# Expert stage of a routed feed-forward layer: loop body of VectorE turned by one step, row buffers freed by the transposes, silu ahead of the scaling

## The edit

On ScalarE, silu of slot s now comes before the scaling of the rows of slot s-1 instead of after it, except at the first slot of each turn of the loop, where the scaling of the last slot is still done at the end of the turn before. On VectorE the copy of the transposed rows moves from the end of the body to its beginning; the order of its instructions stays the same and only the place of the loop's jump in it differs. GpSimd's gathers wait until the rows are transposed (`tx_full`) and no longer until the transposed rows are copied (`tx_taken`).

```diff
@@ ScalarE
+                def silu(n, s):
+                    act.wait_ge(gate_ready, s + 1)
+                    A.activation(sil[:], gc[:], ACT.Silu).then_inc(silu_ready, 1)
+
+                def scale_rows(n, s):
+                    act.wait_ge(y_full, s + 1 + W_SEED)
+                    act.wait_ge(sent, s + 1)
+                    act.wait_ge(share_ready, s + 1)
+                    A.activation(ys[n][:], yb[n % 2][:], ACT.Copy, scale=share[:, n:n + 1]).then_inc(y_ready, 1)
+
                         for n in range(UN):
                             s = it * UN + n
-                            act.wait_ge(gate_ready, s + 1)
-                            A.activation(sil[:], gc[:], ACT.Silu).then_inc(silu_ready, 1)
+                            silu(n, s)
+                            if n > 0:
+                                scale_rows(n - 1, s - 1)
                             act.wait_ge(ta_full, s + 1)
                             A.copy(actT[:].rearrange("p c t -> p (c t)"), ta[:, 0:FF]).then_inc(ta_taken, 1)
-                            act.wait_ge(y_full, s + 1 + W_SEED)
-                            act.wait_ge(sent, s + 1)
-                            act.wait_ge(share_ready, s + 1)
-                            A.activation(ys[n][:], yb[n % 2][:], ACT.Copy, scale=share[:, n:n + 1]).then_inc(y_ready, 1)
+                        scale_rows(UN - 1, it * UN + UN - 1)
@@ VectorE
                 take_rows(0, 1)
-                take_rows(1, 2)
                 with dve.Fori(0, ITERS) as it:
                     with used(dve, it):
                         for n in range(UN):
                             s = it * UN + n
+                            take_rows(n + 1, s + 2)
                             dve.wait_ge(gu_full, s + 1)
...
                             V.tensor_tensor(act_[:], sil[:], uc[:], ALU.mult).then_inc(act_ready, 1)
-                            take_rows(n + 2, s + 3)
@@ GpSimd, twice before the loop and once in it
-                            pool.wait_ge(tx_taken, s + 3 + TX_SEED)
+                            pool.wait_ge(tx_full, s + 3)
```

More of the change, by code:

```diff
@@ L1614, in _ @@
                 take_share(0, 0)
-                pool.wait_ge(tx_taken, 1 + TX_SEED)
+                pool.wait_ge(tx_full, 1)
                 pool.wait_ge(share_ready, 1)
@@ L1620, in _ @@
                 take_rows_index(0, 0)
-                pool.wait_ge(tx_taken, 2 + TX_SEED)
+                pool.wait_ge(tx_full, 2)
                 pool.wait_ge(share_ready, 2)
```

## What the kernel has to compute

```python
scores = jnp.sqrt(jax.nn.softplus(flat @ router_w.T))        # 32 experts
_, idx = jax.lax.top_k(scores + expert_bias, 4)
# probs[token, expert] = the normalised score for the 4 chosen experts, else 0
def body(acc, xs):
    wg, wu, wd, p = xs                                       # 256x512, 256x512, 512x256
    g = jnp.clip(flat @ wg.T, -7, 7); u = jnp.clip(flat @ wu.T, -7, 7)
    return acc + p[:, None] * ((silu(g) * u) @ wd.T), None
out, _ = jax.lax.scan(body, zeros, (gate_w, up_w, down_w, probs.T))
out = out + shared_expert(flat)
```

## The kernel as it stood

| | before |
|---|---|
| time, median of 3 runs | 1299.3 us (1299.2 to 1302.98) |
| profiled execution, its own time | 1303.85 us |
| span in the profile | 1302.1 us |
| granted TensorE clock, mean over the span | 0.937 |
| TensorE busy, whole span | 1030.0 us (79%) |
| VectorE / ScalarE / GpSimd busy | 620.5 / 387.9 / 387.3 us |
| TensorE busy in 850 to 1250 us | 98.13, 98.02, 97.80, 98.14 of each 100 us, granted clock 1.00 |
| VectorE, ScalarE, GpSimd busy in 950 to 1050 us | 29.76, 22.29, 50.77 us |
| busy share of the DMA engines, 950 to 1050 us | 0.76 |

### Its profile

One profiled execution on the slowest core, in us unless ns is written; L12 is line 12 of the kernel. 1 busy time (PEld: TensorE's weight loads), 2 busy tenths in 40 slices (PEclk: granted clock), 3 DMA queues, 4 the chain that ended last, 5 costly groups with the idle time before them and its releaser, 6 DMA issues. The chain is left out here.

```text
span 1302.1 us, 23031 instructions
## 1 busy us (share of the span) xinstructions
PE 1030.0 (79%) x5394; PEld 628.8 (48%) x5395; DVE 620.5 (48%) x1669; ACT 387.9 (30%) x1060; POOL 387.3 (30%) x554
## 2 busy tenths in 40 slices
PE   0534448888858888775899769999999999999994
PEld 0334446667637676663344424444444444444441
DVE  8999926545534455445698512232232223223221
ACT  2211125554525545544202202222222222222221
POOL 0000021221202212201003634544544545555443
PEclk9867669999979999997999979999999999999997
DMA  4033310000000000002005145777587787766683
GB/s 162 13 84 67 66 33 2 2 1 2 2 3 2 2 2 1 2 1 74 1 1 203 65 158 117 205 183 185 139 233 227 173 246 178 202 178 138 140 273 70
DMA packets 51195, 124.70 MB, mean 96 GB/s; under 512 B 21665, under 2 KB 22689, under 8 KB 46385
## 3 DMA queue, kind: packets, MB, share of 16 engines
q0 software_dynamic: 19296, 47.10, 18.7%
q1 hardware_dynamic: 31824, 76.69, 16.9%
HBM read 176.41 MB, written 35.44 MB: 163 GB/s over the span
## 5 line engine op out<-in xcount | busy, mean ns | idle before, releaser
L1507 PE MATMUL ex_gu<-ex_wt,ex_xT 128*128 x680 | 324.5, 600 | 17.0 <-DVE ex_uc L1586 8.5
L1507 PEld LDWEIGHTS ex_gu<-ex_wt,ex_xT 128*128 128x128 f32 x680 | 121.9, 192 | 147.7 <-issue 147.7
L1634 POOL DMA_INDIRECT out_dram<-ex_ys,ex_sidx x84 | 134.0, 1596 | 183.7 <-ACT ex_ys L1566 111.3
L1574 DVE COPY ex_xT<-ex_tx 128x512 f32<-128x512 f32 x86 | 59.5, 692 | 252.5 <-PE ex_tx L1498 252.5
L1544 PE MATMUL ex_y<-ex_wt,ex_actT 128*128 x336 | 158.1, 593 | 0.0
L1566 ACT ACTIVATE ex_ys<-ex_y,ex_share 128x512 f32<-128x512 f32 x84 | 57.8, 688 | 294.3 <-PE ex_y L1544 290.8
L638 ACT ACTIVATE at_pg<-at_watt,at_nmax 128x129 f32<-128x129 f32 (+1 forms) x256 | 113.7, 446 | 66.0 <-DVE at_nmax L754 66.0
L754 DVE CUSTOM_DVE_ANT_0 at_watt<-at_S,at_mask 128x129 f32<-128x129 f32 (+1 forms) x256 | 80.6, 355 | 73.3 <-PE at_S L513 69.5
L1601 POOL DMA_INDIRECT ex_xg<-x_rows,ex_gidx x90 | 90.6, 1007 | 73.8 <-POOL ex_gidx L1598 71.7
L328 PE MATMUL ssm_ps<-ssm_v,ssm_q 64*64 64x64 f32 x1024 | 48.5, 280 | 63.3 <-DVEq L288 63.3
L1589 DVE TENSOR_TENSOR ex_act<-ex_sil,ex_uc 128x256 f32<-128x256 f32 x84 | 36.2, 431 | 116.0 <-ACT ex_sil L1560 116.0
(11 more groups left out here) (307 smaller groups left out, 1875.3 us busy)
## 6 DMA issues: line engine op xcount, KB each, us to landing
ex_wt<-in_wexp_dram SPq DMA_DIRECT2D x89, 1536.0 KB
x_rows<-rt_xa SPq DMA_DIRECT2D x16, 272.0 KB
ssm_rows<-ssm_c SPq DMA_DIRECT2D x8, 512.0 KB, 3.8
H<-ssm_rows SPq DMA_DIRECT2D x16, 256.0 KB, 4.0
out_dram<-H SPq DMA_DIRECT2D x16, 256.0 KB
at_watt<-in_watt_dram SPq DMA_DIRECT2D x1, 1536.0 KB, 8.5
ex_xg<-x_rows,ex_gidx POOLq DMA_INDIRECT x90, 3.8
out_dram<-ex_ys,ex_sidx POOLq DMA_INDIRECT x84, 4.9
```

The costliest lines, as they stand in the source:

```text
L1507: last = M(gu[n % 2][:], xT[n % 2][:, kc, :], wt[:, bass.ds(base + kc * 2 * FF, 2 * FF)], start=(kc == 0), stop=(kc == KC - 1))
L1574: V.tensor_copy(xT[n % 2][:].rearrange("p k t -> p (k t)"), tx[:]).then_inc(tx_taken, 1)
L1634: P.indirect_dma_start(T["acc"], bass.IndirectOffsetOnAxis(ap=sidx[n][:], axis=0), ys[n][:], None, compute_op=ALU.add).then_inc(scattered[ ...
```

## Expected

The prediction took TensorE to bound the expert stage, busy 98 of every 100 us. Its one counted saving, 63 slots x 0.18 us = 11.3 us, gave 1299.3 - 11.3 = 1288 us, range 1282 to 1297 us.

## On the chip

About level: a run takes 0.49% less time than it did.

The changed kernel takes 1293.16 us at the median of 11 runs (1291.46 to 1299.56), beside 1299.3 us (11 runs, 1296.95 to 1306.28) for the kernel before: ratio 0.9951, 95% interval 0.993 to 0.9971. By the ratio that is 6.4 us less, with an interval of 3.8 to 9.1 us.

What follows compares the result with a forecast made beforehand.

Steps and rivals of the forecast that it cites:

- The saving of 0.18 us a slot, in three slots of four (11.3 us): TensorE between first half of `gu` and transposes: silu first removes 0.15 us wait, plus 0.03 us; 63 slots, 11.3 us.
- The 0.03 us: At TensorE's transposes: 0.03 us a slot put beside the 0.15 us wait, for transposes whose weights are loaded ahead.
- No gain from VectorE's moved jump and GpSimd's earlier gathers: VectorE's jump moves to where VectorE is idle, GpSimd's earlier gathers feed buffers already full: nothing counted for either.
- The gap at a turn, taken as TensorE's own jump and left as it is: TensorE at a loop turn: gap without releaser, `gu` needing only clamps of a slot long past; left as it is.
- The way to the other side, a late scatter chain that stops ScalarE: Scatters can't follow the shorter step, ScalarE stops at scaling, TensorE waits for `actT`: 1307 us; slower by over 0.3%: 0.04.

## Looking back

### Why the prediction was right on the slots and short on the turns

**The main cause.** The kernel is 6.4 us faster by the ratio of 0.9951 (medians 1299.3 and 1293.16 us) because ScalarE does silu before the scaling of the slot before. TensorE used to wait 0.15 us a slot at the transposes of `act`, as the product was late. With ScalarE's new order alone and nothing else changed the kernel took 1292.5 us (ratio 0.9923); with VectorE's turned body and GpSimd's new waits alone it took 1301.1 us (0.9999).

**The saving of 0.18 us a slot, in three slots of four (11.3 us).** Right, to the hundredth: from the first half of `gu` to the transposes it was 1.87 us and is 1.72 us, from the transposes to the second half 0.25 and 0.22 us, and the whole slot went from 5.99 to 5.81 us. The 0.03 us was a guess and came out: `act` now ends 1.25 us before the transposes start, and their weights are loaded 0.42 us ahead of them instead of 0.03 us. Over the loop these two stretches are 9.8 and 1.8 us shorter, 11.6 us in all.

**No gain from VectorE's moved jump and GpSimd's earlier gathers.** Borne out within 0.2% for the two without ScalarE's new order. Beside that order a cost of the earlier gathers stays possible: with them the kernel took 1296.22 us (ratio 0.9963, interval 0.9942 to 0.9985), with ScalarE's order alone 1292.5 us (0.9923, 0.9897 to 0.9948). The profile of the kernel before had put 17 of TensorE's gaps at the turns, 8.5 us, down to VectorE's clamp; the prediction did not believe that, because by the code `gu` waits for the clamp of a slot long past. With VectorE's jump moved away the gaps stayed, 20 of them with 8.7 us, now without a releaser: the name in that row was only the event that happened to come last.

**The gap at a turn, taken as TensorE's own jump and left as it is.** This step failed, and it cost 2.5 of the 11.6 us that the slots saved. The gap is TensorE's own, but its length isn't: it is a chain of three register reads, and one of them is held while a scatter is on its way. The scatter of the third slot is clocked by the scaling of that slot, which lies a whole slot before TensorE's turn; when the slot shrank by 0.18 us the turn moved towards the scatter. The read was issued 2.65 us after the scatter's start and is now issued 2.51 us after it, it is let go at about the same moment, 3.3 us after the start, and so takes 0.80 us instead of 0.66. From `y` to `gu` a turn went from 2.34 to 2.48 us at the median, and the 20 turns from 47.07 to 49.56 us together. The same order of distance and length shows with VectorE's and GpSimd's parts alone: issued 2.68 us after the scatter's start, the read took 0.63 us and the turn 2.30 us. With that scatter left out (and its rows missing from the output) the reads took at most 0.32 us and the turns 1.97 us. With one read moved out of the turn the turns were 1.72 us in both orders of ScalarE, and the times 1287.9 and 1301.9 us: there the order is worth 9.9 us by the loops and 14 us by the medians.

**The rest.** A wait of 1.9 us for weights near the end appeared in the profiled execution of the changed kernel and put the loop off by 2.1 us, nearly as much as the turns; the prediction's sum has no term for it. It came in two of the three traces with ScalarE's new order and the original register reads, number of gathers and scatters: in the two where GpSimd also gathers earlier, and not with ScalarE's order alone. With it, 11.6 - 2.5 - 2.1 = 7.0 us is the loop's 6.9. Whether the wait belongs to most executions, and whether the earlier gathers bring it, was not tried.

**The way to the other side, a late scatter chain that stops ScalarE.** It did not come about with the change: the longest wait for a free row buffer was 0.2 us. A near relative of it is real: with one gather of a turn put off by a slot GpSimd fell behind, scatters waited up to 8.4 us for others to land, ScalarE stood up to 5.9 us at the scaling, and the kernel took 1311 us. There it waited for the share that GpSimd copies and not for a free row buffer, and the kernel before slowed down alike, to 1314.5 us.

### What to carry to other kernels

- Work out the order of the queue of an engine that is mostly idle: ScalarE was busy a quarter of the time here, and the wait that counted was one instruction standing behind another that could not start yet.
- A gap in which an engine waits for nothing that the profile shows is not a constant. Look at what its sequencer does in it; where it reads registers from memory, shortening the work around it may move the read into another engine's transfer. Keep such reads out of the places where the matmul queue runs dry, and then put silu ahead of the scaling across the turn as well, which wasn't tried here.
- When a saving repeats n times in the trace and the kernel gets less, add up the stretches of the bounding engine one by one; here three sums gave back every tenth.

### What the runs showed of the hardware

- A register read from on-chip memory took 0.26 to 0.31 us on all five engines as a rule. Issued 2.1 to 3.1 us after the start of a GpSimd scatter (512 columns of float32 in 128 rows, added in memory), it was mostly held: between 775 and 1270 us 98 of 98 such reads in the changed kernel took over 0.35 us and 91 of 99 in the kernel before, up to 1.03 us; of the others 14 of 511 and 18 of 498. In the traces of the other eight kernels it was 687 of 787. The Trainium skill, Runtime: NRT & Kernel Launch, section Instruction fetch mechanics, puts a register loaded by TENSOR_LOAD, in the runtime's own loads, at about 200 ns; no read here was that short.
- The DMA records of these traces point at the scatter's data. Counted off in order, 128 packets of 2 KB to a scatter, the first of them starts 2.17 us after the scatter at the median. The eight reads of the kernel before that were not held belong to scatters whose first packet started late, 2.99 to 5.23 us after them. One is the second read of the last turn: issued 2.65 us after the scatter like the others, it took 0.31 us and the turn 2.02 us. But 15 of the 91 held reads belong to scatters with a first packet later than 2.3 us as well. The reads were of partition 0; what exactly they wait for was not tried.
- The held time lies behind the 1.59 us that the profile shows for the scatter; its packets start 2.17 us after it, and its data land 4.9 us after the issue. This fits what the Trainium skill says in Perfetto Trace Analysis, section Per-engine timelines: the profile's row of a DMA issued by GpSimd ends when its descriptors are written, not when its data have moved. So a scatter's bar in the timeline is no guide to when it disturbs others.
